# 59 expert tiles instead of 60, with a single last tile behind the pair loops

## What was changed

The rounding up to an even number goes. Tile 58, an even one, stands alone behind the loops; tile 59 is not run. The arrays of the routing that have an entry for each tile shrink from 60 to 59 entries. The trip counts of the loops of PE, ACT and DVE stay as they were (28, 28 and 27), and each of these engines has one written-out tile less behind its loop; the loop of the load queue has one trip less and one written-out half behind it.

```diff
--- before.py
+++ after.py
@@ -45,7 +45,8 @@
 ST = 256
 STT = ST // P
 NTILE = (TOP * B * S + E * (ST - 1)) // ST
-NTILE += NTILE % 2
+PAIRS_OF = NTILE // 2
+assert NTILE % 2 == 1
 CAP = B * S + ST
 NSLOT = E * CAP + ST
 NB = 4
@@ -369,15 +370,16 @@
 
             ahead(0, 0)
             ahead(0, 1)
-            with sp.Fori(1, NTILE // 2 - 1) as it:
+            with sp.Fori(1, PAIRS_OF - 1) as it:
                 ahead(it, 0)
                 ahead(it, 1)
+            ahead(PAIRS_OF - 1, 0)
             e = expert(NTILE - 1)
             sp.wait_ge(s_y, STT * (NTILE - 2))
-            bias_down(e, 1)
+            bias_down(e, 0)
 
             for slot in range(2):
-                sp.wait_ge(s_st[slot], 16 * STT * (NTILE // 2))
+                sp.wait_ge(s_st[slot], 16 * STT * (PAIRS_OF + 1 - slot))
             q = NT // 4
             for i in range(4):
                 sp.dma_start(x1[:, i * q:(i + 1) * q, :], acc[0:B * S].rearrange("(q n p) d -> q p n d", q=4, p=P)[i]).then_inc(s_acc[i], 16)
@@ -489,9 +491,10 @@
                                                  in_=y_sb[:, slot, t, :], in_offset=None, bounds_check=B * S + ST - 1,
                                                  compute_op=ALU.add).then_inc(s_st[slot], 16)
 
-            for it in range(NTILE // 2):
+            for it in range(PAIRS_OF):
                 add(it, 0)
                 add(it, 1)
+            add(PAIRS_OF, 0)
 
             for n in range(0, NT, POOL_SHARE):
                 pool.wait_ge(s_recip2, n // (NT // 4) + 1)
@@ -746,13 +749,12 @@
             turn(0, 0)
             tile(0, 0, True)
             tile(0, 1, True)
-            with pe.Fori(1, NTILE // 2 - 1) as it:
+            with pe.Fori(1, PAIRS_OF) as it:
                 tile(it, 0, True)
                 tile(it, 1, True)
-            tile(NTILE // 2 - 1, 0, True)
-            tile(NTILE // 2 - 1, 1, False)
+            tile(PAIRS_OF, 0, False)
             for hc in range(HC):
-                down(NTILE - 1, 1, hc)
+                down(NTILE - 1, 0, hc)
 
         @blk.scalar
         def _(act):
@@ -855,11 +857,10 @@
                 up_high(0, 0, k)
             tile(0, 0, True)
             tile(0, 1, True)
-            with act.Fori(1, NTILE // 2 - 1) as it:
+            with act.Fori(1, PAIRS_OF) as it:
                 tile(it, 0, True)
                 tile(it, 1, True)
-            tile(NTILE // 2 - 1, 0, True)
-            tile(NTILE // 2 - 1, 1, False)
+            tile(PAIRS_OF, 0, False)
 
             q = NT // 4
             for i in range(4):
@@ -1163,14 +1164,13 @@
             for it in range(2):
                 tile(it, 0, True)
                 tile(it, 1, True)
-            with dve.Fori(2, NTILE // 2 - 1) as it:
+            with dve.Fori(2, PAIRS_OF) as it:
                 tile(it, 0, True)
                 tile(it, 1, True)
-            tile(NTILE // 2 - 1, 0, True)
-            tile(NTILE // 2 - 1, 1, False)
-            result(NTILE // 2 - 1, 0)
-            name(NTILE // 2 - 1, 1)
-            result(NTILE // 2 - 1, 1)
+            tile(PAIRS_OF, 0, False)
+            result(PAIRS_OF - 1, 1)
+            name(PAIRS_OF, 0)
+            result(PAIRS_OF, 0)
 
             q = NT // 4
 
```

## The program it belongs to

```python
gate_logits = jnp.einsum('bsd,de->bse', x, Wg)
topw, sel = jax.lax.top_k(gate_logits, 3)
topw = jax.nn.softmax(topw, axis=-1)
cw = jnp.einsum('bsk,bske->bse', topw, jax.nn.one_hot(sel, 12))
h = gelu(jnp.einsum('bsd,edh->ebsh', x, Wup) + bup[:, None, None, :])   # H = 1024, exact gelu
y = jnp.einsum('ebsh,ehd->ebsd', h, Wdown) + bdown[:, None, None, :]
ffn = jnp.einsum('bse,ebsd->bsd', cw, y)
x = _layernorm(x + ffn)
```

## The kernel as it stood

| what | value |
|---|---|
| time, median of 3 | 2863.57 us (2860.51 to 2864.18) |
| span of the profiled execution | 2857.2 us |
| PE busy | 2597.7 us (91%) |
| DVE busy | 2243.2 us (79%) |
| ACT busy | 1880.4 us (66%) |
| POOL busy | 569.8 us (20%) |
| PE's share of the chain that ended last | 80% |
| L716 (down), matmuls | x2880 |
| L735 (up), matmuls | x1440 and x1440 |

### One profiled run, no edit

The page is one execution under the profiler, slowest core; times in us unless marked ns, Lnnn a source line. Parts: engine busy times, 40 slices in busy tenths (PEclk is TensorE's granted clock), DMA queues, the critical chain, the costliest instruction groups (busy, mean ns, idle before and its releaser), DMA issues.

```text
span 2857.2 us, 52625 instructions
## 1 busy us (share of the span) xinstructions
PE 2597.7 (91%) x16512; PEld 1362.0 (48%) x16512; DVE 2243.2 (79%) x3753; ACT 1880.4 (66%) x3495; POOL 569.8 (20%) x796
## 2 busy tenths in 40 slices
PE   7789999999999999999999999978379999999993
PEld 3323223223223223223322222227279999999993
DVE  8898778778878878778778787707568998888885
ACT  0027777767777767777777677763168888888882
POOL 0332202202202202202203100015722222222222
PEclk9879999999999999999999999996589999999997
DMA  1000000000000000000001000003545464554434
GB/s 65 15 1 1 1 1 1 1 2 1 1 1 1 1 2 1 1 1 1 1 19 42 1 1 1 1 5 107 178 140 144 114 171 117 139 149 115 115 55 136
DMA packets 85336, 132.25 MB, mean 46 GB/s; under 512 B 15648, under 2 KB 74400, under 8 KB 79008
## 3 DMA queue, kind: packets, MB, share of 16 engines
q1 hardware_dynamic: 63264, 101.21, 11.2%
q0 software_dynamic: 21888, 28.72, 5.4%
HBM read 164.52 MB, written 40.87 MB: 72 GB/s over the span
## 4 chain that ended last, share of the span: by engine, by line
PE 80%; DVE 8%; issue 4%; ACT 3%; POOL 3%; DMA 1%; ACTq 0%; SPq 0%; POOLq 0%; DVEq 0%
PE bank L584 19%; PE bank L596 18%; PE wide L554 14%; PE bank L716 12%; PE wide L735 6%; PE bank L735 6%; POOL slots L477 3%; PE bank L541 2%; ACT probs L787 2%; DVE mpart L931 1%; PE bank L562 1%; PE wide L701 1%; DVE qk L909 1%; DVE kq L906 1%; DVE kq L903 1%
## 5 line engine op out<-in xcount | busy, mean ns | idle before, releaser
L787 ACT ACTIVATE probs<-bank 128x512 f32<-128x512 f32 x2048 | 1166.2, 596 | 452.2 <-PE bank L584 420.4
L931 DVE TENSOR_REDUCE mpart<-wide 128x1 f32<-128x1024 f32 x1024 | 1222.7, 1219 | 302.3 <-PE wide L554 299.1
L584 PE MATMUL bank<-kq 98*128 98x512 bf16 x2048 | 780.7, 386 | 45.6 <-ACT probs L787 16.6
L554 PE MATMUL wide<-kq 96*128 96x512 bf16 x2048 | 625.8, 388 | 18.8 <-DVE mpart L931 10.0
L584 PEld LDWEIGHTS bank<-kq 98*128 98x128 bf16 x2048 | 195.1, 96 | 887.2 <-ACT probs L787 740.1
L596 PE MATMUL bank<-probs,vw 128*20 128x512 f32 x4096 | 541.1, 600 | 8.1 <-ACT probs L787 5.8
L716 PE MATMUL bank<-w_r,h_r 128*128 128x256 f32 x2880 | 384.3, 283 | 1.2 <-DVE kq L1141 1.2
L716 PEld LDWEIGHTS bank<-w_r,h_r 128*128 128x128 f32 x2880 | 362.6, 192 | 1.4 <-DVE kq L1141 1.4
L488 POOL DMA_INDIRECT acc<-kq,dest x120 | 194.0, 1617 | 547.3 <-DVE kq L1141 506.7
L554 PEld LDWEIGHTS wide<-kq 96*128 96x128 bf16 x2048 | 193.0, 99 | 130.3 <-DVE mpart L931 24.2
L735 PE MATMUL wide<-x_r,w_r 128*128 128x256 f32 x1440 | 209.2, 289 | 6.4 <-DVE w_r L1093 4.9
(11 more groups left out here) (148 smaller groups left out, 2257.4 us busy)
## 6 DMA issues: line engine op xcount, KB each, us to landing
v_all<-w_exp SPq DMA_DIRECT2D x120, 1024.0 KB
kq<-slots SPq DMA_DIRECT2D x60, 264.0 KB, 3.1
bdn_sb<-b_exp SPq DMA_DIRECT2D x60, 128.0 KB, 2.1
kq<-x_t SPq DMA_DIRECT2D x8, 512.0 KB, 3.6
v_all<-x SPq DMA_DIRECT2D x4, 1024.0 KB, 9.8
acc<-kq SPq DMA_DIRECT2D x4, 1024.0 KB, 4.7
v_all<-acc SPq DMA_DIRECT2D x4, 1024.0 KB, 9.9
out<-v_all SPq DMA_DIRECT2D x4, 1024.0 KB, 4.5
```

The costliest lines, as they stand in the source:

```text
L554: last = nc.tensor.matmul(wide[i % 2][:, c * 512:(c + 1) * 512], kq[0:SPLIT, slot, 0, h, t * P:(t + 1) * P], kq[0:SPLIT, slot, 1, h, half ...
L584: nc.tensor.matmul(banks[4 + h % 2][:, :], kq[0:ROWS, slot, 1, h, kt * P:(kt + 1) * P], kq[0:ROWS, slot, 0, h, qc * QC:(qc + 1) * QC], sta ...
L787: nc.scalar.activation(probs[:, step % 2, h, :], banks[4 + h % 2][:, :], ACT.Exp, scale=float(1.0 / np.sqrt(HD))).then_inc(s_exp, 1)
L931: nc.vector.tensor_reduce(mpart[:, h, i // NK, i % NK:i % NK + 1], wide[i % 2][:, :], X, ALU.max).then_inc(s_Sred, 1)
```

## Measured

New time over old: 0.9953, so close to no change.

| | kernel before | with 59 tiles |
|---|---|---|
| time, median of 5 runs each | 2861.11 us (2858.23 to 2864.18) | 2848.49 us (2846.02 to 2850.74) |
| span of the profiled execution | 2857.2 us | 2846.7 us |

The ratio is 0.9953, with a 95% interval of 0.9941 to 0.9964: 12.6 us less, between 10.3 and 16.9. The kernel before stands here with its two later runs included; its first three had a median of 2863.57 us.

The account below looks back on a forecast made before the run. The prediction took the matrix engine to bound the tile stage, so one tile less removes one period: 2863.6 - 11.95 = 2851.6 us, between 2848.5 and 2854.5, with chance 0.96 of faster by over 0.2%.

Parts of the forecast that it names:

- the level from which the saving was subtracted: Whole kernel: 2863.6 us before the change, less 11.95; the three earlier times spread over 3.7 us, named the main uncertainty.
- That an empty tile costs as much as a full one: Late tile stage: the window at 2709 us still has 103 instructions in 12.00 us, so dropping the last tile saves 11.95.
- That PE bounds the stage: Tile stage: the matrix engine sets the pace, busy for all 119.20 us of a ten-tile stretch at full granted clock.
- off the path: Tile stage: the shorter load of DVE, ACT, POOL and DMA does not count; DVE is busy 107.29 us of 119.20.
- That the tail keeps its length: Behind the last tile: down's last stretch (5.67 us), scaling, indirect additions, reload and second norm should keep their length.
- That the moved code would not cost more than it saves: Routing-to-tiles change or loop exit: instruction waits above the 12 us saved would end near 2869 us; slower given 0.01.
- The gain of a tenth of a microsecond at most from routing arrays of 59 entries: Routing, ahead of the tiles: arrays lose one entry of 60, worth about a tenth of a microsecond at most.

## Review

### Why the prediction missed its range, and what held

**The main cause.** The measured outcome is one tile's turn on the matrix engine (PE). In the tile stage of the kernel before, PE is busy for 119.20 us of 119.20 with ten tiles, and each tile opens 11.95 us after the one ahead of it. Running 59 tiles instead of 60 shortened the stretch from the first tile's opening to the last one's from 702.1 to 689.8 us, and the kernel from 2861.11 to 2848.49 us. That it is the tile, and not the way the loops end, is shown by the counts around it: with 58, 59, 60 and 61 tiles on one chip the kernel took 2835.67, 2848.66, 2860.18 and 2872.39 us, a slope of 12.2 us, where 58 and 60 end with a written-out pair of tiles, as the kernel before does, and 59 and 61 with a single tile, as the changed one does.

**The step that failed is the level from which the saving was subtracted, and the width of the range around it.** The prediction took the median of three runs, 2863.57 us, subtracted 11.95 and came to 2851.6, with a low end of 2848.5; the measured median is 2848.49, below that end by a hundredth. The miss of 3.1 us is in two parts. 2.46 us are the level: with two more runs the median of the unchanged kernel fell to 2861.11 us, and nine runs elsewhere gave 2860.18. The other 0.67 us are the saving, 12.62 in place of 11.95. The medians can't tell that from scatter, since the repeated comparison gave 11.52; some of it may be the gap in the tail that is told below. The prediction did name the 3.7 us spread of the three runs as its main uncertainty, but put only 3.1 us below its value, while both medians, of before and of after, can move. On which side of 2848.5 a median fell is chance: the same changed kernel, run again, had 2848.66.

**That an empty tile costs as much as a full one: right, though the row named for it does not show an empty tile.** The prediction read this from a late window, with 103 PE instructions in 12.00 us at 56 GB/s. That rate tells that no weights are loaded, not that the tile is empty: in the kernel before, a window ahead of the last weight loads, so one with filled tiles, has the same 56 GB/s and the same work (columns: window, length, PE, PEld, DVE, ACT, POOL busy with counts, granted clock, DMA share, GB/s):

```profile
2626.00:2638.00 12.00, 12.00 (x102) 12.00 (x102) 10.87 (x26) 9.72 (x20) 3.12 (x2) 1.00 0.31 56
2638.00:2650.00 12.00, 12.00 (x103) 12.00 (x102) 10.71 (x26) 9.72 (x20) 3.28 (x2) 1.00 0.51 139
```

The conclusion holds all the same: the openings are 11.94 to 11.96 us apart at the very end of the kernels with 58, 59, 60 and 61 tiles, and 11.95 or 11.96 on average from the third opening on, so whatever a tile holds, its turn is the same.

**That PE bounds the stage: right, with a near second wall that the prediction passed over as "off the path".** With a third of the matmuls left out of every tile (all else as before) the kernel took 2825.0 us beside 2860.2, and the period fell only from 11.95 to 11.36 us, where the matmuls left out had taken 3.8: PE then waited 2.1 us in each tile for the low part of the up weights from DVE, the vector engine. DVE had been busy for 107.3 of 119.2 us; with fewer matmuls it was busy for 10.58 us of each tile and waited 0.68 us more for ScalarE. The page "Perfetto Trace Analysis" of the Trainium skill (section "Identifying the Most-Contended Engine") warns that the busy share of matmuls is a poor measure of headroom and has one look at the weight loads' busy share, among others, instead; the trace agrees with the verdict here, as weight loads too are busy for 119.20 of 119.20 us, and the run with fewer matmuls settles it. The low part is a subtraction on DVE of 1024 columns, which took 1223 ns in the trace. The Trainium skill's page "VectorE: DVE Perf Modes" (section on the TRN2 errata) times an fp32 add of two tensors as (N + 151) / 0.96 ns, from which the estimate for 1024 columns is 1224 ns. The trace agrees, so this second wall is DVE's plain rate and not a disturbance.

**That the tail keeps its length: right within 0.7 us, and that small part is not scatter.** From the last opening to the end of the span it is 71.97 us in the profile before and 71.34 in the one after. The difference is a longer gap ahead of the last indirect additions, 1.21 us against 0.48. The form does not make it: the kernel with 58 tiles, which ends with a written-out pair as before, has a tail of 71.47 us and a gap of 0.48, and the two further profiles with a single last tile have 71.21 and 71.28 us with the same gap. The sixtieth tile does: both profiled kernels that end on it (the one before, and the one with fewer matmuls) have the gap of 1.21 us, and in the kernel with 61 tiles, too, POOL's first addition of the sixtieth tile starts after idle time that the profile puts to "issue", though off the path there. So about 0.7 us goes with that one place in POOL's written-out additions, and it left the path with the tile. What makes POOL late there stays open, and the medians are too coarse to show 0.7 us.

**That the moved code would not cost more than it saves: right.** The other way that the prediction allowed for, a wait for instructions dearer than the 12 us saved and an end near 2869 us, did not come. The gain of a tenth of a microsecond at most from routing arrays of 59 entries is worked out from no row, and no run shows it: from attention's last exponential to the first opening it is 168.0 to 168.3 us in three profiles with 60, 60 and 58 entries and 168.4 to 169.2 in three of the new form.

**What else the profiles differ in is ahead of the tiles.** The last exponential of attention, in code that the change does not touch, starts at 1914.9, 1915.8 and 1916.8 us in three profiles that end with a pair (60 and 58 tiles, and 60 with fewer matmuls) and at 1917.2, 1917.3 and 1916.7 us in three that end with a single tile, and the first tile opens at 2083.1, 2084.1 and 2084.8 us against 2085.6, 2086.1 and 2085.9. Whether the single last tile makes the stage start a microsecond or two later or this is chance stays open, as three profiles of each don't tell it; between the medians the two forms differ by 0.73 and 0.05 us.

### What to carry to other kernels

Where one engine is busy for the whole of a stage and its units follow at a fixed distance, a unit that is taken away is worth that distance, full or empty, whatever the loop's end looks like; rounding a count up to fit a pair loop costs one whole unit. Taking work out of every unit on that engine alone is another matter, as the next engine then sets the distance: a third fewer matmuls, 3.8 us of a tile's 11.95, brought the tiles only 0.6 us closer. And when a saving is known to a few tenths, the range around the resulting time is set by the scatter of the level, so it must be as wide as that of two medians of few runs.

### What the runs showed of the hardware that was not expected

- With a third fewer matmuls the mean granted clock of PE over the window from 2238 to 2358 us was 0.92 in place of 1.00 (a mean over its two levels, 2.4 and 1.2 GHz); PE now waited about 2.1 us in each tile. It was busy for 98.43 us of 119.20 with 725 instructions, 136 ns for each where it had been 119, so fewer matmuls made each one dearer.
- The indirect additions took POOL 2165 ns on average in the kernel with a third fewer matmuls and 1617 ns in the one before, though neither their number nor their size had changed. DVE's busy time had risen from 107.29 to 110.49 us of 119.20. No run here isolates why.

```profile
L488 POOL DMA_INDIRECT acc<-kq,dest x120 | 259.8, 2165 | 442.4 <-DVE kq L1141 367.7
```
